# First attention of a two-layer model: rings of three banks, half-size exponentials, another order of a tile's end, and bias rows split on 64 partitions

### What is the reference?

```python
# first block: x is (4, 1024, 128); 16 heads of 8 columns
xn = layernorm(x)
q, k, v = rope(xn @ Wq.T + bq), rope(xn @ Wk.T + bk), xn @ Wv.T + bv
attn = softmax(q @ k.T / sqrt(8))                 # full rows of 1024 keys, per head
x = x + (attn @ v) @ Wo.T + bo + ffn_quantized(xn)  # fp6 blocks of 32
# second block, first part: 16 heads of 64 columns
xn = layernorm(x)
g    = sigmoid(xn @ Wf - dt_bias)                 # gate of the linear attention
gate = sigmoid(xn @ Wg + bg)
# then a linear attention over time, and six layers of window attention and ffn
```

### What does the change do?

- Scores: three banks in turn, counted by half heads, for all tiles. Exponents: three banks in turn, each a half head, and one exponential of 512 columns for each (before: two buffers of a whole head, one exponential of 1024 columns).
- A tile's end chain: the transpose of the next queries moves from step 10 of a tile to step 3, the transposes of the output from step 7 to 9, the projection from 9 to 11, the residual on VectorE from 10 to 11, the last step of the layernorm from the next tile's step 0 to step 15.
- Bias rows: loaded as 64 partitions by 16 columns (before: one row of 1024 on 96 partitions), split in three parts by GpSimd ahead of the quantization of the tiles, and put into the rows that the matmul reads by six small DMAs. The mask of the decay table: sixteen operations of 128 columns (before: one of 2048).

```diff
+BANKS = 3
-    load(keep["brow"][:, 0, :], io["L1_attn_dt_bias"].partition_broadcast(96))
-    load(keep["brow"][:, 1, :], io["L1_attn_bg"].partition_broadcast(96))
+    for k, n in enumerate(("L1_attn_dt_bias", "L1_attn_bg")):
+        load(keep["brow"][:, k, :], io[n].rearrange("(p j) -> p j", p=BROWS))
...
-        pS = ps("pS", [P, 2, 512])
-        pE = ps("pE", [P, 2, NT, P])
+        pS = ps("pS", [P, BANKS, 512])
+        pE = ps("pE", [P, BANKS, NT // 2, P])
...
+            pool.wait_ge(keep["attn1_in"], ATTN1_IN)
+            ch.do(pool.tensor_scalar(brow[:, 0, :], brow[:, 0, :], -1.0, None, ALU.mult))
+            for m in range(3):
+                ch.do(pool.tensor_copy(bsplit[:, m], brow[:]))
+                if m < 2:
+                    ch.do(pool.tensor_tensor(brow[:], brow[:], bsplit[:, m], ALU.subtract))
+            pool.sem_inc(keep["b_split"], 1)
...
-            pool.tensor_tensor(dec, dec, keep["before"][:].unsqueeze(1).broadcast_to([P, HEADS, P]), ALU.mult)\
-                .then_inc(s["t_set"], 1)
-            for k in range(2):
-                for r in (0, 32, 64):
-                    ch.do(pool.tensor_copy(btmp, brow[:, k, :]))
-                    ch.do(pool.tensor_copy(bparts[r:r + 1, k, :], btmp[r:r + 1]))
-                    ch.do(pool.tensor_tensor(brow[:, k, :], brow[:, k, :], btmp, ALU.subtract))
+            for h in range(HEADS):
+                ins = pool.tensor_tensor(dec[:, h], dec[:, h], keep["before"][:], ALU.mult)
...
+                    for part in range(2):
+                        e = 2 * (n * HEADS + h) + part
+                        act.wait_ge(s["e_ready"], e + 1)
+                        act.activation(PT[:, (n * HEADS + h) % RING, 4 * part:4 * part + 4], pE[:, e % BANKS],
+                                       ACT.Exp, scale=SCALE0).then_inc(s["exp_done"], 1)
...
-                before = k - 2 if k <= HEADS else k - 1
-                if before >= 0:
-                    pe.wait_ge(s["max_done"], 2 * before + a + 1)
+                j = 2 * k + a
+                if j >= BANKS:
+                    pe.wait_ge(s["max_done"], j - BANKS + 1)
...
-                if part == 0 and n * HEADS + h >= 2:
-                    pe.wait_ge(s["exp_done"], n * HEADS + h - 1)
+                e = 2 * (n * HEADS + h) + part
+                if e >= BANKS:
+                    pe.wait_ge(s["exp_done"], e - BANKS + 1)
...
+                    if h == 3 and n + 2 <= last:
+                        turn_q(n + 2, "q_slots", "q_turned")
-                    if n > 0 and h == 7:
+                    if n > 0 and h == 9:
                         turn_out(n - 1)
-                    if n > 0 and h == 9:
+                    if n > 0 and h == 11:
                         project(n - 1)
-                    if h == 10 and n + 2 <= last:
-                        if n > 0:
-                            pe.wait_ge(s["y_used"], n)
-                        turn_q(n + 2, "q_slots", "q_turned")
```

More of the change, by code:

```diff
@@ L103 @@
 ATTN1_IN = 16 * 17
+BROWS = 64
+B_ROWS = 16 * 6
 FFN_IN = 16 * 7
@@ L289, in l0_phase @@
         twoQ = (qTm[:], Ktok[:].rearrange("p (c a) s -> p c (a s)", a=2))
-        pS = ps("pS", [P, 2, 512])
-        pE = ps("pE", [P, 2, NT, P])
-        pE2 = pE[:, 0].rearrange("p (a c) t -> p a (c t)", a=2)
+        pS = ps("pS", [P, BANKS, 512])
+        pE = ps("pE", [P, BANKS, NT // 2, P])
         pM = ps("pM", [P, 512])
@@ L332, in _ @@
             load_later(sp, io, keep)
+            sp.wait_ge(keep["b_split"], 1)
+            for m in range(3):
+                for k in range(2):
+                    sp.dma_start(keep["bparts"][32 * m:32 * m + 1, k, :].rearrange("o (p j) -> o p j", p=BROWS),
+                                 keep["bsplit"][:, m, k, :]).then_inc(keep["b_rows"], 16)
         W_IN = 16 * 10
@@ L363, in _ @@
             pool.wait_ge(s["w_quant"], 1)
+            ch.do(pool.memset(keep["ones"][:], 1.0))
+            ch.do(pool.memset(keep["bparts"], 0.0))
+            brow, bsplit = keep["brow"], keep["bsplit"]
+            pool.wait_ge(keep["attn1_in"], ATTN1_IN)
+            ch.do(pool.tensor_scalar(brow[:, 0, :], brow[:, 0, :], -1.0, None, ALU.mult))
+            for m in range(3):
+                ch.do(pool.tensor_copy(bsplit[:, m], brow[:]))
+                if m < 2:
+                    ch.do(pool.tensor_tensor(brow[:], brow[:], bsplit[:, m], ALU.subtract))
+            pool.sem_inc(keep["b_split"], 1)
             pool.wait_ge(s["u_ready"], 1)
@@ L372, in _ @@
             dec = keep["Dec"].rearrange("p a c t -> p (a c) t")
-            pool.tensor_tensor(dec, dec, keep["before"][:].unsqueeze(1).broadcast_to([P, HEADS, P]), ALU.mult)\
-                .then_inc(s["t_set"], 1)
[L376 to L379, removed]
-            for k in range(2):
-                for r in (0, 32, 64):
-                    ch.do(pool.tensor_copy(btmp, brow[:, k, :]))
-                    ch.do(pool.tensor_copy(bparts[r:r + 1, k, :], btmp[r:r + 1]))
-                    ch.do(pool.tensor_tensor(brow[:, k, :], brow[:, k, :], btmp, ALU.subtract))
+            for h in range(HEADS):
+                ins = pool.tensor_tensor(dec[:, h], dec[:, h], keep["before"][:], ALU.mult)
+            ins.then_inc(s["t_set"], 1)
+            pool.wait_ge(s["t_set"], 2)
             def follow(plan):
@@ L487, in tile @@
                 for h in range(HEADS):
-                    act.wait_ge(s["e_ready"], n * HEADS + h + 1)
                     stood = n * HEADS + h - RING
@@ L492, in tile @@
                         act.wait_ge(s["o_ready"], stood // QUAD + 1)
-                    act.activation(PT[:, (n * HEADS + h) % RING], pE[:, h % 2], ACT.Exp, scale=SCALE0)\
-                       .then_inc(s["exp_done"], 1)
-                    if n > 1 and h == 2:
+                    for part in range(2):
[3 more added lines that the diff above has]
+                                       ACT.Exp, scale=SCALE0).then_inc(s["exp_done"], 1)
+                    if n > 1 and h == 3:
                         keep_xn2(n - 2)
-                    if n > 0 and h == 4:
+                    if n > 0 and h == 5:
                         keep_o(n - 1)
-                    if n > 0 and h == 8:
+                    if n + 2 <= last and h == 5:
+                        keep_q(n + 2)
+                    if n > 0 and h == 11:
                         keep_out(n - 1)
-                    if n + 2 <= last and h == 11:
-                        keep_q(n + 2)
                     if n < last and h == 14:
@@ L584, in half_scores @@
                     pe.wait_ge(s["q_kept"], n + 1)
-                bank = pE2 if k < HEADS and k % 2 else pS[:]
-                before = k - 2 if k <= HEADS else k - 1
-                if before >= 0:
-                    pe.wait_ge(s["max_done"], 2 * before + a + 1)
+                j = 2 * k + a
+                if j >= BANKS:
+                    pe.wait_ge(s["max_done"], j - BANKS + 1)
                 r = rows_of(h)
-                pe.matmul(bank[:, a, :], twoQ[n % 2][r, h // 2, :], kT[r, h // 2, a * 512:a * 512 + 512],
+                pe.matmul(pS[:, j % BANKS, :], twoQ[n % 2][r, h // 2, :], kT[r, h // 2, a * 512:a * 512 + 512],
                           start=True, stop=True).then_inc(s["s_ready"], 1)
@@ L597, in exponents @@
                     pe.wait_ge(s["qe_kept"], n + 1)
-                if part == 0 and n * HEADS + h >= 2:
-                    pe.wait_ge(s["exp_done"], n * HEADS + h - 1)
+                e = 2 * (n * HEADS + h) + part
+                if e >= BANKS:
+                    pe.wait_ge(s["exp_done"], e - BANKS + 1)
                 r = rows_of(h)
                 for j in range(4 * part, 4 * part + 4):
-                    mm = pe.matmul(pE[:, h % 2, j, :], kT[r, h // 2, j * P:j * P + P], qTe[r, h // 2, :],
+                    mm = pe.matmul(pE[:, e % BANKS, j % 4, :], kT[r, h // 2, j * P:j * P + P], qTe[r, h // 2, :],
                                    start=True, stop=True)
-                if part:
-                    mm.then_inc(s["e_ready"], 1)
+                mm.then_inc(s["e_ready"], 1)
             def values(n, q, part):
                 if part == 0:
-                    pe.wait_ge(s["exp_done"], n * HEADS + QUAD * (q + 1))
+                    pe.wait_ge(s["exp_done"], 2 * (n * HEADS + QUAD * (q + 1)))
                     if n > 0 and q == 0:
@@ L652, in tile @@
                         turn_xn2(n - 2)
-                    if n > 0 and h == 6:
+                    if h == 3 and n + 2 <= last:
                         if n > 1:
                             pe.wait_ge(s["xn2_kept"], n - 1)
+                        turn_q(n + 2, "q_slots", "q_turned")
+                    if n > 0 and h == 6:
+                        if n + 2 <= last:
+                            pe.wait_ge(s["q_kept"], n + 3)
+                        elif n > 1:
+                            pe.wait_ge(s["xn2_kept"], n - 1)
                         turn_o(n - 1)
-                    if n > 0 and h == 7:
```

(35 more changed lines are left out.)

### What did one profiled run look like?

The page is one execution under the profiler, slowest core; times in us unless marked ns, Lnnn a source line. Parts: engine busy times, 40 slices in busy tenths (PEclk is TensorE's granted clock), DMA queues, the critical chain, the costliest instruction groups (busy, mean ns, idle before and its releaser), DMA issues. The chain is left out here.

```text
span 1118.7 us, 24277 instructions; the slowest of 8 cores (1112.7 to 1118.7 us)
## 1 busy us (share of the span) xinstructions
PE 900.7 (81%) x9467; PEld 585.6 (52%) x9467; DVE 884.1 (79%) x1762; ACT 617.9 (55%) x1034; POOL 388.0 (35%) x653
## 2 busy tenths in 40 slices
PE   2678757777888846798998999898898989898973
PEld 1315535563566633455565656556565656555562
DVE  7987697623987755889888998898889888988952
ACT  1745535565555303465666666656656666665651
POOL 6088970002222126423423332343243233323410
PEclk9999868897999976999999999999999999999995
DMA  7500000000000021121134114311421242121110
GB/s 191 136 1 2 2 1 2 2 3 2 1 1 1 1 92 42 39 68 48 39 93 116 40 39 124 86 39 41 135 72 39 58 133 58 40 72 44 39 40 16
DMA packets 37811, 55.81 MB, mean 50 GB/s; under 512 B 7024, under 2 KB 19822, under 8 KB 36910
## 3 DMA queue, kind: packets, MB, share of 16 engines
q1 hardware_dynamic: 30918, 43.56, 15.6%
q10 hardware_dynamic: 6760, 10.48, 2.9%
HBM read 22.23 MB, written 0.33 MB: 20 GB/s over the span
## 5 line engine op out<-in xcount | busy, mean ns | idle before, releaser
L1617 PE MATMUL PR<-Wqkv,XA 128*128 128x512 f32 x360 | 196.5, 632 | 50.5 <-DVE t2q L1810 30.1
L1431 POOL TENSOR_TENSOR qc<-qc,t2q 128x512 f32<-128x512 f32 x60 | 75.1, 1273 | 327.7 <-DVE t2q L1810 327.7
L798 DVE TENSOR_REDUCE mxh<-pS 128x1 f32<-128x512 f32 x144 | 91.2, 682 | 33.1 <-PE pS L591 30.5
L1617 PEld LDWEIGHTS PR<-Wqkv,XA 128*128 128x128 f32 x360 | 55.1, 193 | 113.2 <-issue 99.2
L493 ACT ACTIVATE PT<-pE 128x1024 f32<-128x1024 f32 x80 | 79.7, 1026 | 32.3 <-PE pE L603 32.2
L1519 ACT ACTIVATE kT<-PS 64x512 f32<-64x512 f32 x120 | 71.0, 592 | 34.4 <-PE PS L1633 33.5
L1529 ACT ACTIVATE E<-E 128x512 f32<-128x512 f32 x60 | 37.8, 630 | 84.8 <-DVE E L1874 84.8
L1809 DVE TENSOR_TENSOR qc<-PR,t_cos_q 128x512 f32<-128x512 f32 x60 | 41.5, 691 | 47.8 <-PE PR L1617 25.9
L1431 POOL TENSOR_TENSOR kc<-kc,t2k 128x512 f32<-128x512 f32 x60 | 75.1, 1273 | 7.8 <-POOL rr L1452 7.8
L1489 ACT ACTIVATE sqb<-PR 128x512 f32<-128x512 f32 x60 | 32.6, 595 | 81.0 <-PE PR L1617 81.0
L1714 PE MATMUL PF<-xnT,W 128*128 128x128 f32 x360 | 57.8, 299 | 14.3 <-ACT G L1545 10.1
(11 more groups left out here) (286 smaller groups left out, 2248.0 us busy)
## 6 DMA issues: line engine op xcount, KB each, us to landing
V<-V SPq DMA_DIRECT2D x180, 128.0 KB, 2.4
V<-V SPq DMA_DIRECT2D x120, 64.0 KB, 2.1
Wqkv<-in_L_ffn_Wqkv ACTq DMA_DIRECT2D x4, 1536.0 KB, 6.8
Wqkv<-in_L_ffn_Wqkv SPq DMA_DIRECT2D x2, 1536.0 KB, 9.2
Wo<-in_L_ffn_Wo ACTq DMA_DIRECT2D x4, 512.0 KB, 9.7
W<-in_L_ffn_W ACTq DMA_DIRECT2D x4, 341.0 KB
Wo<-in_L_ffn_Wo SPq DMA_DIRECT2D x2, 512.0 KB, 10.4
W<-in_L_ffn_W SPq DMA_DIRECT2D x2, 341.0 KB
```

The costliest lines, as they stand in the source:

```text
L798: dve.tensor_reduce(mxh[:, h, a:a + 1], bank[:, a, :], AX_X, ALU.max).then_inc(s["max_done"], 1)
L1431: ins = pool.tensor_tensor(dst, dst, halves(t2[:])[:, :, e, :], ALU.add)
L1617: pe.matmul(PR[:, h, :], tile(XA, n), Wqkv[:, l % 2, c:c + 512], start=True, stop=True)\
```

### How fast was the old version?

| | |
|---|---|
| median of three runs | 1121.65 us (1119.51 to 1124.53) |
| profiled execution, its own time | 1120.52 us |
| its span, slowest core (core 0) | 1118.7 us |
| spans of the eight cores | 1112.7 to 1118.7 us |
| core 1 (eight tiles in the first attention) | 1118.1 us |
| mean granted TensorE clock, core 0 and core 1 | 0.946 and 0.937 of full speed |
| exponentials of the first attention on core 0 | from 86.7 to 241.8 us |
| exponentials of the first attention on core 1 | from 90.1 to 337.4 us |
| busy on core 0: PE, DVE, ACT, POOL | 900.7, 884.1, 617.9, 388.0 us |

### Faster or slower?

Run time went down by 2.5%.

The changed kernel takes 1094.26 us (median of four runs, 1092.04 to 1095.39), the kernel before, beside it, 1122.44 us: a ratio of 0.9748, with a 95% interval of 0.972 to 0.9777, or 28.2 us. 1097 us was forecast, in a range of 1085 to 1111 us.

What follows compares the result with a forecast made beforehand. It took VectorE's maxima, waiting 30.5 us for TensorE's scores, to set the first attention's pace. Savings of 15 us for the tiles and 10 for the bias rows gave 25 us, 1097 us, 8 times in 10 between 1085 and 1111.

Steps and rivals of the forecast that it cites:

- What sets the pace: First attention: VectorE's maxima set the pace; on core 0 it idles 33.1 us before them, 30.5 waiting for TensorE's scores.
- 15 us for the tiles: First attention, core with five tiles: 3.5 to 4 us saved in each of four tiles, 15 of the 30.5 us.
- three score banks give VectorE three maxima to live on: First attention: three maxima of 0.62 us, 1.9 us, bridge TensorE's absence, where two gave 1.2; most 0.6 us waits go.
- 10 us for the bias rows: VectorE's small operations beside GpSimd's bias split: three lose about 5 us, eight about 6; 11 saved, 1 left to mask products.
- ScalarE pays: First attention exponentials: two halves cost perhaps 0.1 us more, 1.6 us a tile; little shows, as ScalarE waits 32.2 us.
- The way to slower: TensorE may stop for ScalarE at three half-size buffers: 3 us more per tile, 1125 us; slower by over 0.5%: chance 0.04.
- What is saved reaches the end: After the first attention: later phases need only the finished tiles, so what is saved there should reach the end.

### Why was the prediction right in sum and wrong in one share?

**The main cause.** VectorE and TensorE wait less in the first attention. Three parts make up the way from 1123.49 us, the kernel before beside the partial kernels, to 1094.26 (28.2 us against the kernel before in the changed kernel's own round). (1) VectorE's small operations were held until a running GpSimd operation of 1 to 4.5 us ended: the new bias split and mask alone, in the old kernel, saved 14.7 us (to 1108.78). (2) TensorE stopped two or three times a tile for VectorE's end chain: moving the chain later, with the old banks, saved 6.9 us more (to 1101.88). (3) The third bank of scores with half-size exponentials saved the last 7.6 us, but nothing without the moved chain (1110.97 against 1108.78). Read where the second attention begins, as the mean of the four cores with five tiles, the same three steps are 10.4, 11.1 and 5.0 us (254.1, 243.7, 232.6 and 227.6 us). The shares differ because the latest core sets the time, and because the part behind took longer once the chain was moved.

**What sets the pace: right.** The prediction said that VectorE's row maxima set the pace of the first attention and that their 30.5 us of waiting for scores were what could be won. VectorE's work stayed the same and its wait fell to 9.8 us; core 0 left the first attention 30.7 us earlier, the four cores with five tiles 26.5 us on average.

**15 us for the tiles: right in sum, wrong in whom it credits.** It gave three banks 1.9 us to bridge each burst of value products, read a wait of about 0.6 us after each of the eight bursts, and let the moved chain help. All but the bias came to 14.5 us (1108.78 to 1094.26), but the step "three score banks give VectorE three maxima to live on" fails as a cause by itself: with the banks and the old chain the whole time was no shorter, and the first attention itself shorter by only some 2 us. The reading of a clean tile (one without the bias work beside it) was off too. On core 1 of the kernel before, between the copies of a tile's sums at 168.04 and 200.42 us, VectorE waits seven times, 6.8 us in all; five of the waits are 0.5 to 0.8 us, and more than half of the time lies in two:

```profile
177.28 2.68 DVE L798 TENSOR_REDUCE mxh<-pS 128x1 f32<-128x512 f32 x4 [2.74 <-PE pS L591]
181.01 1.29 DVE L798 TENSOR_REDUCE mxh<-pS 128x1 f32<-128x512 f32 x2 [1.05 <-PE pS L591]
```

The first comes after a stop of TensorE, 1.28 us, for VectorE's divide. TensorE serves scores and exponents in one order, and while it stands for the divide, the residual or the norm, no bank is refilled, whether there are two or three; in three clean tiles these stops came to 7.8 us with the old banks, 10.5 us with the new, and to none with the moved chain. Nor does a wait cost its own length only: the mean granted clock in those tiles rose from 0.91 with the bias alone to 1.00 with all, and TensorE's busy time fell from 74.1 to 64.4 us for the same matmuls. The Trainium skill, in "Perfetto Trace Analysis", section "Optimizing Tensor Performance", advises that independent matmul groups rotate through PSUM banks so that emptying one overlaps filling the next. Here it paid 7.6 us once TensorE no longer stopped, and shortened nothing in the whole time before that.

**10 us for the bias rows: right for its tile, too small for the old kernel.** The prediction added eleven stretched operations, 11 us, and took one off. In the old kernel the tile in which they fall shrank on core 0 from 45.3 to 34.5 us, 10.8 us; in the finished kernel the old work, put back, stretched it from 29.2 to 37.2 us. The whole time moved by 14.7 and 8.3 us. On core 0 of the old kernel two later tiles of unchanged code shrank as well, by 0.9 and 2.4 us, the second at a granted clock of 1.00 instead of 0.88; the sum had no term for that, and why the clock was higher there is not shown. Cutting the old work into pieces showed the mechanism: GpSimd busy longer, VectorE's operation 0.44 us instead of 2.13, and 7.2 us won back. So it is the length of one GpSimd operation that costs. The Trainium skill says in "SBUF — State Buffer", section "Who interferes with whom", that the two engines share a pair of SBUF ports under an exclusive lock: a VectorE instruction with two SBUF inputs contends with a GpSimd instruction that reads SBUF, one in a two-port mode contends for the whole instruction, and on trn2 a tensor_reduce never does. The trace agrees: in the kernel before a subtraction of two inputs on 16 columns took 2.14 us instead of 0.18, while a reduction from SBUF (L805) took its usual 0.19 us beside a subtraction of GpSimd, and the operation behind it, from 143.14 us on, was held until that subtraction was through, at 144.77 us:

```profile
142.65 2.12 POOL L384 TENSOR_TENSOR brow<-brow,W 96x1024 f32<-96x1024 f32 x1
142.92 0.19 DVE L805 TENSOR_REDUCE mx<-mxh 128x16 f32<-128x32 f32 x1
143.14 1.67 DVE L806 TENSOR_SCALAR m<-mx 128x16 f32<-128x16 f32 x1
```

**ScalarE pays little: true of its own time, not of the ring.** It was to pay 1.6 us a tile, mostly hidden. Two heads take 2.06 us in halves against 1.95 us whole, 0.9 us for the sixteen heads of a tile. In the last tile, which has no maxima, more shows: 16.7 us with the half-size exponentials and 14.3 us with the whole ones. With the third bank of scores taken away again the kernel took 1110.07 us, 8.2 more than with the old buffers; on core 0 the opening (the maxima of the first tile, ahead of any exponential) on two banks is 3.6 us of it. The third bank buys this back twice, 15.8 us.

**The way to slower: it did not come, but its mechanism is there.** TensorE was feared to stop for ScalarE in front of the half-size ring, 3 us a tile. It waits there 5.2 us in three tiles with the old chain and 1.9 in the changed kernel. The 1125 us given for this case do not follow from the 3 us: on five tiles, with both gains gone, they would be some 15 us above the kernel before.

**What is saved reaches the end: not all.** Of the 30.7 us of core 0, 3.5 were given back behind the start of the second attention; on the four cores with five tiles it was 2.4 us on average, 2.1 of them before the first sum of the first window layer. It goes with the moved chain: from that start to the end every profiled kernel with it took 863.1 to 865.9 us on these cores, every one with the old chain 858.3 to 862.8. The granted clock between 40 and 108 us after the start, 0.92 on core 0 instead of 1.00, does not explain it, since core 6 of the changed kernel had 1.00 and took as long as the others, 863.2 us. The cause stays open.

### What carries over to other kernels?

When one engine feeds several buffers in program order, first move what makes it stop, then add a buffer: the third bank, with its half-size exponentials, was worth 0 us with the stops and 7.6 without. Operations of GpSimd that run beside a busy VectorE should be short, or done early; cutting them in eight, and one in sixteen, won 7.2 us although GpSimd then worked longer. Test the parts of a change in both orders, since a part's worth alone (0 or 14.7 us) and its worth last (7.6 or 8.3) differ; and read it at the end of its own stage as well, since what follows can give some back.

### What was not expected of the hardware?

Cores that run the same code were granted different clocks in it. In the second attention, 40 to 108 us after its start, the mean granted clock was 1.00 on three of the four cores with five tiles and 0.92 on the fourth in the kernel before, and 0.92 on three and 1.00 on the fourth in the changed kernel, with TensorE busy 57.8 us of 68 at 1.00 and 60.6 to 60.7 at 0.92. Why it fell after some 2 us of idling on one core and not on another was not settled. And halving an exponential of 1024 columns cost only 0.05 us a head in a row of them (2.06 us for four halves, 1.95 for two whole ones). So the loss of the half-size ring in the last tile, 2.4 us, probably lies in its depth, three half heads instead of four, more than in ScalarE's time; the two were not tried apart.
